# Another order of the same work on four engines in a two-layer graph network kernel

### What is the reference?

```python
h = maximum(layernorm(x), 0)
# layer 0: attention whose score depends on the row alone
h0 = h @ W;  s = h0 @ (a1 + a2);  e = leaky_relu(s, 0.2)
att = softmax(where(adj > 0, e[:, :, None], -9e15), axis=2)
x = x + elu(att @ h0)
h = maximum(layernorm(x), 0)
# layer 1: convolution branch, message branch, gated update
c = relu(bn1(conv1(h.T)));  c = bn2(conv2(c))          # conv2: 17 taps, pad 8
x_conv = relu(c + h.T).T
s = h @ w_se.T + b_se
A = exp(-squared_distance(s, s))                      # times a mask: adj
x_nmp = A @ relu(h @ w_msg.T + b_msg)
gi = concat([x_conv, x_nmp]) @ w_ih.T + b_ih;  gh = h @ w_hh.T + b_hh
r, z = sigmoid(gi_r + gh_r), sigmoid(gi_z + gh_z)
n = tanh(gi_n + r * gh_n)
x = x + (1 - z) * n + z * h
```

### What was edited?

No instruction is added, removed or altered. Only the lists of calls change their order, on GpSimd, TensorE, ScalarE and VectorE. The diff, cut to the places that matter here:

```diff
 # GpSimd
             constants()
-            pads()
             attention_vector()
             rstd(0, var0, var0_ready, rstd0, rstd0_ready)
             vectors()
+            pads()
+            row_kinds(0)
             rstd(1, var0, var0_ready, rstd0, rstd0_ready)
-            row_kinds(0)
...
             total(0)
-            mid_weights()
             shares(0)
+            conv2_sums(0)
             weigh(1)
             total(1)
-            conv2_sums(0)
+            row_kinds(2)
             shares(1)
             conv2_sums(1)
-            row_kinds(2)
             weigh(2)
             total(2)
             rstd(0, var1, var1_ready, rstd1, rstd1_ready)
+            mid_weights()
 # TensorE
             hidden_state(0)
-            spare(P_y[0], 2)
+            hidden_state(1)
             messages(0)
-            hidden_state(1)
             conv1(0)
             messages(1)
             conv1(1)
+            hidden(0, 2)
             hidden(0, 1)
-            hidden(0, 2)
-            hidden(0, 0)
-            conv2_parts(0, 0, 6)
-            features(0)
-            conv2_parts(0, 6, 8)
             pe.wait_ge(x1T_ready, 1)
             spare(P_conv2[0], 10)
+            conv2_parts(0, 0, 6)
+            hidden(0, 0)
+            features(0)
+            conv2_parts(0, 9, 11)
+            conv2_parts(0, 6, 8)
             hidden_state(2)
-            conv2_parts(0, 9, 11)
             distances(0)
+            conv2_parts(0, 11, 15)
             conv2_parts(0, 8, 9)
-            conv2_parts(0, 11, 15)
             messages(2)
             conv1(2)
             conv2_parts(0, 15, 20)
+            conv2_parts(0, 20, 22)
+            conv2_parts(0, 22, 24)
+            conv2_parts(0, 24, 26)
             aggregate(0, 0)
-            conv2_parts(0, 20, 22)
+            aggregate(0, 1)
+            conv2_parts(1, 0, 4)
             features(1)
...
 # ScalarE
             message(0)
+            conv2_high(3)
+            ih_weights()
+            conv2_high(4)
+            feature_rows(0)
+            conv2_residual(0)
             conv2_high(5)
-            feature_rows(0)
+            affinity(0, 0)
             hidden_state(2)
-            affinity(0, 0)
-            new_hidden(0)
             affinity(0, 1)
...
 # VectorE
             feature_low(0)
+            normalise(2, x1, mv1, rstd1, rstd1_ready, n1, n1_ready)
             conv2_low(3)
-            normalise(2, x1, mv1, rstd1, rstd1_ready, n1, n1_ready)
+            message_low(0)
+            conv2_low(4)
+            mask_affinity(0, 0)
+            conv2_low(5)
             hidden_low(2)
-            conv2_low(4)
-            message_low(0)
-            mask_affinity(0, 0)
             conv2_common(0)
             messages(2)
             messages(3)
-            conv2_low(5)
+            ih_weights()
+            affinity_low(0, 0)
             feature_high(1)
-            affinity_low(0, 0)
```

More of the change, by code:

```diff
@@ L508, in _ @@
             differences(0)
+            differences_low(0)
             rstd(2, var1, var1_ready, rstd1, rstd1_ready)
-            differences_low(0)
             mask_affinity(0, 1)
-            old_state(0)
             differences(1)
@@ L515, in _ @@
             mask_affinity(1, 1)
+            old_state(0)
             old_state(1)
@@ L718, in _ @@
             degrees(*graphs(0)[0])
+            neighbours(0)
             degrees(*graphs(1)[0])
-            neighbours(0)
-            project(0)
             pe.wait_ge(ident_ready, 1)
@@ L724, in _ @@
             neighbours(1)
+            project(0)
             degrees(*graphs(2)[0])
@@ L730, in _ @@
             spare(P_y[0], 5)
+            spare(P_y[0], 2)
+            project(2)
             residual(0)
-            project(2)
             hidden_state(0)
-            spare(P_y[0], 2)
+            hidden_state(1)
             messages(0)
-            hidden_state(1)
             conv1(0)
@@ L755, in _ @@
             conv2_parts(0, 15, 20)
+            conv2_parts(0, 20, 22)
+            conv2_parts(0, 22, 24)
+            conv2_parts(0, 24, 26)
             aggregate(0, 0)
-            conv2_parts(0, 20, 22)
+            aggregate(0, 1)
+            conv2_parts(1, 0, 4)
             features(1)
-            conv2_parts(0, 22, 24)
-            aggregate(0, 1)
-            conv2_parts(0, 24, 26)
+            conv2_parts(1, 9, 13)
+            conv2_parts(1, 4, 6)
             distances(1)
-            conv2_parts(1, 0, 4)
-            nmp_gate(0, 0)
             nmp_gate(0, 2)
-            conv_gate(0, 0)
             nmp_gate(0, 1)
             conv_gate(0, 1)
+            nmp_gate(0, 0)
+            conv_gate(0, 0)
+            hidden(1, 2)
+            residual(1)
             conv_gate(0, 2)
-            conv2_parts(1, 4, 6)
-            conv2_parts(1, 9, 13)
+            conv2_parts(1, 13, 17)
             conv2_parts(1, 6, 9)
             aggregate(1, 0)
-            conv2_parts(1, 13, 17)
             aggregate(1, 1)
             conv2_parts(1, 17, 26)
-            residual(1)
-            hidden(1, 2)
             hidden(1, 0)
+            hidden(1, 1)
             nmp_gate(1, 0)
@@ L783, in _ @@
             conv_gate(1, 2)
-            hidden(1, 1)
             nmp_gate(1, 1)
@@ L958, in _ @@
             front(0)
-            mid_weights()
             row_counts(0)
             sums_out(0)
+            front(1)
+            mid_weights()
             row_counts(1)
-            hh_weights()
-            front(1)
             weights(0)
             normalise(2)
+            front(2)
+            sums_out(1)
             weights(1)
             far_part(0)
-            sums_out(1)
-            front(2)
             row_counts(2)
             elu(0)
+            hh_weights()
             far_part(1)
+            weights(2)
             conv2_high(0)
@@ L976, in _ @@
             conv2_high(1)
-            weights(2)
             sums_out(2)
             conv2_high(2)
-            conv2_high(3)
             far_part(2)
+            residual(0)
             hidden_state(0)
-            residual(0)
             hidden_state(1)
             elu(2)
-            ih_weights()
             conv1_out(0)
-            conv2_residual(0)
-            conv2_high(4)
+            new_hidden(0)
             diff_high(0)
             message(0)
+            conv2_high(3)
[3 more added lines that the diff above has]
+            conv2_residual(0)
             conv2_high(5)
-            feature_rows(0)
+            affinity(0, 0)
             hidden_state(2)
-            affinity(0, 0)
-            new_hidden(0)
             affinity(0, 1)
             affinity_high(0, 0)
-            conv2_residual(1)
             conv1_out(1)
             affinity_high(0, 1)
+            diff_high(1)
             message(1)
-            diff_high(1)
+            aggregated(0)
+            conv2_out(0)
+            conv2_out(1)
             feature_rows(1)
-            aggregated(0)
             affinity(1, 0)
             affinity(1, 1)
-            conv2_out(0)
-            conv2_out(1)
+            reset_gate(0)
             affinity_high(1, 1)
-            reset_gate(0)
+            affinity_high(1, 0)
+            residual(1)
+            update_gate(0)
+            new_hidden(1)
             reset_gate(1)
-            update_gate(0)
-            affinity_high(1, 0)
             update_gate(1)
+            conv2_residual(1)
             new_state(0)
@@ L1020, in _ @@
             conv2_out(3)
-            residual(1)
-            new_hidden(1)
             reset_gate(2)
@@ L1285, in result @@
                 dve.scalar_tensor_tensor(x2T[:, t, c], gated_change[:, t, c], 0.5, old_sum[:, t, c], ALU.mult, ALU.add).then_inc(x2T_ready, 1)
+            statistics(0, x_sb, st0)
             constants()
-            statistics(0, x_sb, st0)
             moments(0, st0, mv0)
@@ L1292, in _ @@
             statistics(1, x_sb, st0)
-            mask(*graphs(0)[0])
             moments(1, st0, mv0)
             normalise(0, x_sb, mv0, rstd0, rstd0_ready, n0, n0_ready[0])
-            mask(*graphs(1)[0])
[L1297 to L1302, removed]
+            mask(*graphs(0)[0])
+            scores(0)
+            front_low(0)
+            statistics(2, x_sb, st0)
+            variance(1, mv0, var0, var0_ready)
+            moments(2, st0, mv0)
+            leaky(0)
+            variance(2, mv0, var0, var0_ready)
+            mask(*graphs(1)[0])
             normalise(1, x_sb, mv0, rstd0, rstd0_ready, n0, n0_ready[1])
-            leaky(0)
             leads(0)
-            mask(*graphs(2)[1])
             logits(0)
@@ L1311, in _ @@
             leads(1)
-            mask(*graphs(2)[0])
+            mask(*graphs(2)[1])
+            scores(2)
             inverse(0)
             logits(1)
-            scores(2)
+            mask(*graphs(2)[0])
+            front_low(2)
             attended(0)
+            grown(0)
             leaky(2)
+            leads(2)
             inverse(1)
-            grown(0)
```

(46 more changed lines are left out.)

### What did one profiled run look like?

One profiled execution on the slowest core, in us unless ns is written; L12 is line 12 of the kernel. 1 busy time (PEld: TensorE's weight loads), 2 busy tenths in 40 slices (PEclk: granted clock), 3 DMA queues, 4 the chain that ended last, 5 costly groups with the idle time before them and its releaser, 6 DMA issues.

```text
span 83.5 us, 1673 instructions; the slowest of 8 cores (81.0 to 83.5 us)
## 1 busy us (share of the span) xinstructions
PE 62.3 (75%) x408; PEld 57.8 (69%) x408; DVE 56.8 (68%) x184; ACT 41.5 (50%) x99; POOL 31.5 (38%) x68
## 2 busy tenths in 40 slices
PE   0000696999956679577999659999999999999800
PEld 0000685999945567367988359999899999989600
DVE  2062495789998879989029999937957655354660
ACT  0510307876499578654284594097357102084530
POOL 4201989978949003391004955701400000023000
PEclk9999999999999999999999985899999999999999
DMA  0989989600000000000000000000000000300003
GB/s 0 179 135 249 320 242 316 265 34 0 4 0 8 0 0 4 0 0 0 0 0 8 0 0 0 0 0 0 0 8 0 0 0 0 130 0 12 0 0 126
DMA packets 2602, 4.26 MB, mean 51 GB/s; under 512 B 288, under 2 KB 1568, under 8 KB 2592
## 3 DMA queue, kind: packets, MB, share of 16 engines
q1 hardware_dynamic: 2016, 3.35, 13.8%
q10 hardware_dynamic: 576, 0.79, 3.6%
HBM read 3.62 MB, written 0.52 MB: 50 GB/s over the span
## 4 chain that ended last, share of the span: by engine, by line
PE 48%; DVE 13%; issue 11%; POOL 10%; DMA 8%; ACT 4%; DVEq 1%; ACTq 1%; POOLq 0%
PE bank L652 8%; DMA att_sb<-att 8%; PE bank L654 7%; PE bank L653 7%; PE bank L522 6%; PE bank L523 5%; PE bank L524 5%; POOL rstd L409 3%; PE bank L529 3%; PE bank L610 2%; PE bank L572 2%; DVE w2L L1165 2%; PE bank L673 2%; DVE feat L1208 1%; DVE ms L1176 1%
## 5 line engine op out<-in xcount | busy, mean ns | idle before, releaser
L652 PE MATMUL bank<-diffH,w2H 128*128 128x256 f32 x34 | 10.5, 308 | 1.9 <-DVE w2L L1165 1.8
L654 PE MATMUL bank<-diffH,w2L 128*128 128x256 f32 x34 | 10.3, 302 | 0.0
L653 PE MATMUL bank<-diffL,w2H 128*128 128x256 f32 x34 | 10.1, 298 | 0.0
L480 POOL TENSOR_TENSOR x<-hT,zT 128x512 f32<-128x512 f32 x2 | 3.0, 1519 | 15.1 <-ACT zT L791 15.1
L652 PEld LDWEIGHTS bank<-diffH,w2H 128*128 128x128 f32 x34 | 7.0, 205 | 2.5 <-issue 2.5
L533 PE MATMUL bank<-att_sb,a_bc 128*128 128x128 f32 x2 | 0.8, 488 | 8.5 <-POOL a_bc L376 8.5
L654 PEld LDWEIGHTS bank<-diffH,w2L 128*128 128x128 f32 x34 | 7.0, 206 | 0.0
L653 PEld LDWEIGHTS bank<-diffL,w2H 128*128 128x128 f32 x34 | 7.0, 206 | 0.0
L474 POOL TENSOR_TENSOR aff<-aff,adjT_sb 128x512 f32<-128x512 f32 x2 | 2.6, 1290 | 11.5 <-ACT aff L912 11.5
L533 PEld LDWEIGHTS bank<-att_sb,a_bc 128*128 128x128 f32 x2 | 0.5, 313 | 8.5 <-issue 8.5
L652 PE MATMUL bank<-oddH,w2H 128*128 128x256 f32 x18 | 5.5, 303 | 1.0 <-DVE oddL L1156 1.0
(11 more groups left out here) (164 smaller groups left out, 219.8 us busy)
## 6 DMA issues: line engine op xcount, KB each, us to landing
w_raw<-conv2b SPq DMA_DIRECT2D x1, 576.0 KB, 11.9
adjT_sb<-adjT SPq DMA_DIRECT2D x2, 256.0 KB, 7.4
adjT_sb<-adjT ACTq DMA_DIRECT2D x2, 256.0 KB, 8.4
w_raw<-conv2a SPq DMA_DIRECT2D x1, 512.0 KB, 11.2
out<-c SPq DMA_DIRECT2D x4, 128.0 KB, 1.8
ih_raw<-ih SPq DMA_DIRECT2D x1, 384.0 KB, 12.0
x_sb<-tokens SPq DMA_DIRECT2D x1, 256.0 KB, 7.4
hh_raw<-hh SPq DMA_DIRECT2D x1, 192.0 KB, 10.0
```

The costliest lines, as they stand in the source:

```text
L480: pool.tensor_tensor(old_sum[:, t], hT[:, t], x1T[:, t], ALU.add).then_inc(old_sum_ready, 1)
L652: pe.matmul(result, w2H[:, k, :], mH[:, :, window], start=first, stop=False)
L653: pe.matmul(result, w2H[:, k, :], mL[:, :, window], start=False, stop=False)
L654: end = pe.matmul(result, w2L[:, k, :], mH[:, :, window], start=False, stop=last)
```

### How long did it take before?

| | |
|---|---|
| time, median of 3 runs | 84.43 us (84.22 to 84.89) |
| profiled execution: its own time | 85.06 us |
| span of its cores | 81.0 to 83.5 us |
| mean granted TensorE clock of its cores | 0.978 to 0.988 |
| busy, share of the slowest core's span | TensorE 75%, VectorE 68%, ScalarE 50%, GpSimd 38% |
| chain that ended last, by engine | TensorE 48%, VectorE 13%, issue 11%, GpSimd 10%, DMA 8% |

### What did the forecast say?

The prediction took TensorE, busy without a break from 49 to 79 us, as the bound; 1.5 + 0.6 + 0.9 - 0.8 - 0.5 + about 0.5 gave 2.2 us gained, so 82.2 us, range 80.3 to 84.7 us.

### What happened to the run time?

Run time went down by 4.1%.

The kernel after took 81.5 us (median of 4 runs, 80.58 to 81.94), the kernel before 84.5 us (84.22 to 84.89) beside it. The ratio is 0.9593, 95% interval 0.9537 to 0.965, which is 3.4 us of 84.5. Every ratio in this document is taken from the fast runs alone, as some executions of any kernel are in a slower state, while a median is of all runs; where the two differ, the ratio counts.

The account below looks back on a forecast made before the run.

Parts of the forecast that it names:

- Spares and hidden product into the waits: TensorE, ahead of the convolution and the feature transpose: spares and hidden product fill waits for oddL and feat, 1.5 us gained.
- The wait for w2L: TensorE's 1.8 us wait goes, VectorE making the last weight group sooner; conv1(2) may wait 1.2 us instead: 0.6 us gained.
- The clock: TensorE, 49 to 60 us: a shorter gap may spare slow time worth 1.8 us, counted by half: 0.9 us gained.
- lost to the pads: Layer 0, GpSimd: pads now come behind the vectors, when unit 0 waits for it: 0.8 us lost.
- won by unit 2: The earlier unit 2: about 0.5 us gained.
- VectorE fuller behind 49 us: Work that comes sooner finds VectorE fuller, at 8.95 of 11 us in 49 to 60 us: 0.5 us lost.

### Why was the prediction right, and where it was too small?

The prediction named 82.2 us, a range of 80.3 to 84.7 us and faster as the likely case; the kernel took 81.5 us. It forecast a gain of 2.2 us and 3.0 us came by the medians (84.5 to 81.5), 3.4 us by the ratio of 0.9593.

- **Cause of the outcome.** TensorE bounds the kernel from layer 1's convolution on, and the new orders let it run with almost no wait there. From the last matmul of conv1(1) to the end of the last matmul, with the same matmuls in both kernels, it took 46.3 us on five cores and 47.8 us on three before, and 42.7 us on six and 43.8 us on two after. Two groups of moves gain when made alone. One is on TensorE: ten spare matmuls and a hidden product put where it had waited for oddL (the low part of the convolution's input) and feat (the features for the distances). Alone in the kernel before they gave a ratio of 0.9843 (85.02 to 83.39 us by the medians). The other is the order of layer 1 on VectorE, ScalarE and TensorE together, alone 0.9867 (85.03 to 83.40 us). The product is 0.971; the kernel after has 0.9593.
- **The rest of the outcome, 1.2%.** It is about as large as the intervals of the two ratios. The traces show where it lies on the cores whose clock didn't fall. Of the 3.6 us there the three lists gave 0.6 us, the spares and the hidden product 1.4 us alone but 1.8 us when taken out of the kernel after. The 1.2 us that are left are the difference between the run with the three lists alone (45.7 us) and the kernel after without its spares' move (44.5 us on four cores, though 45.6 on four). Those two differ in layer 0, which left this stretch alone (42.7 us with it put back), in GpSimd's order of layer 1 and in a few moves of VectorE and two convolution groups on TensorE. Which of these does it was not isolated, and by their ratios, 0.9867 and 0.9841, the two runs don't differ.
- **Spares and hidden product into the waits: counted 1.5 us.** Right: 1.3 us by the ratio when done alone, and 2.6% when undone in the kernel after.
- **The wait for w2L, the low part of the last weight group: counted 0.6 us, because conv1(2) would wait 1.2 us for hTL, the low part of unit 2's state, instead.** This is the step that failed, in two ways. The new wait didn't come: the prediction kept VectorE's mask of the affinities, which stands ahead of hTL in the list, at its 1.79 us, but it took that long only beside GpSimd's mask, and in its new place it takes 0.69 us; hTL was done 0.7 us before TensorE read it. And the wait was no term by itself. With only VectorE's stretch around it reordered, the 1.8 us for w2L went, 1.8 us for affL (the low part of the masked affinities) came, and the time stood (84.93 against 85.02 us). Taken out of the kernel after, the same stretch cost 3.4 us of waiting and 6.7% of the time. Its price is that of the whole set of lists, 1.3% or 1.1 us with the clock, not that of one wait.
- **The clock: counted by half, 0.9 us.** The mechanism was right. Before, three of eight cores had a granted clock of 0.84 to 0.88 in 49 to 60 us, behind the 1.8 us wait, and took 1.5 us longer for it, where the prediction had 1.8 us as the full price; the time is that of the slowest core. After, and with the three lists, every core has a granted clock of 1.00 in that place. With the 0.6 us for w2L this makes 1.5 us counted for what the three lists measured as 1.1 us. That the sum is near is partly luck, as the reason of the first term was wrong.
- **Layer 0: 0.8 us lost to the pads, 0.5 us won by unit 2.** Nearly nothing in sum, and no run contradicts it: with layer 0's old orders in the kernel after the ratio was 0.9616, with the new ones 0.9593, and the interval is 1.3% wide to either side. The pads are in the trace (0.96 us, from 12.39 to 13.35 us on the core of the page). On cores whose first matmul comes after 8 us the way from it to the first transpose of layer 1's state grew from 18.4 to 18.9 us to 19.3 us on two, and to 20.5 us on a third, whose spares ran at half pace there. The way on from there to the first convolution part took 7.6 us with layer 0's old orders and 7.0 us or less with the new ones.
- **VectorE fuller behind 49 us: 0.5 us lost.** Missed, with the wrong sign on most cores. VectorE was busy for 8.95 us of 49 to 60 us on the slowest core before and for 5.49 us after, and over the whole span its busy time fell by 4.0 us with the same 184 instructions. Only two cores of eight wait there, 1.2 us for feat.

### What carries over to other kernels?

A wait that one move removes is worth its length only if the bounding engine finds its next inputs ready; look at the producers of the next three or four instructions too, on every engine, since in fixed lists one late call holds all behind it. Here VectorE's part of the new order gained nothing alone, two engines' parts lost 6.5%, and three gained 1.3%, so reorder the lists that feed one another together, and test them together. Take out of a list what stands ready behind a call that must wait (3.6 us on VectorE here), and put filler work into the waits rather than between real work.

### What did the runs show of the hardware?

**Instructions of VectorE can stand still beside a long one of GpSimd.** Two lines of the timelines of the kernel before, GpSimd's and VectorE's:

```profile
36.62 1.34 POOL L470 TENSOR_TENSOR diffL<-diff,diffH 128x544 fp32r<-128x544 f32 x1
...
36.80 1.18 DVE L1208 TENSOR_TENSOR feat<-nsq,feat 128x8 f32<-128x8 f32 x1
```

8 columns took 1.18 us and ended at 37.98 us, GpSimd's at 37.96. So it was on all eight cores, and after, with GpSimd's diffL done before it, the same instruction took 0.17 to 0.18 us on all eight. The Trainium skill, "SBUF — State Buffer", section "Who interferes with whom", says that the two engines share a pair of ports under an exclusive lock, and that a VectorE instruction with two SBUF inputs contends with a GpSimd one that reads SBUF; the trace agrees with its 1.18 against 0.17 us. But not all of that 1.0 us is won, and one input is enough: in the kernel after a cast of 24 columns that stands ahead of it runs beside diffL (36.53 to 37.89 us) instead.

```profile
37.09 0.84 DVE L1185 CAST feat<-ms 128x24 fp32r<-128x24 f32 x1
```

It took 0.18 us in the kernel before, and with the spares' move taken out of the kernel after TensorE still waited 0.7 us for feat of pair 0. The mask (1.79 to 0.69 us) and this L1208 make 2.1 of the 4.0 us that VectorE's busy time fell; the next largest falls (a lead of 4 columns from 1.24 to 0.17 us, an h0L from 1.31 to 0.42) are of instructions that ran beside a GpSimd one of 1.3 us or more as well. It doesn't show for GpSimd's small instructions: in the kernel after L1208 ran in 0.17 us within the 1.04 us of an rstd of GpSimd (38.59 to 39.63 us).

**The clock after a gap differs from core to core.** A stretch of 5 us from shortly before the end of the w2L wait in the kernel before, on core 0 and, below it, on core 2, where the same wait of 1.81 us ended 0.56 us sooner:

```profile
48.50:53.50 5.00, 4.47 (x25) 4.50 (x26) 4.79 (x13) 2.46 (x5) 3.63 (x3) 0.66 0.00 0
```

```profile
48.00:53.00 5.00, 4.53 (x38) 4.56 (x39) 4.79 (x13) 3.11 (x7) 3.70 (x3) 1.00 0.00 0
```

After the same gap one core had 25 matmul rows at 0.66 and the other 38 at 1.00. The Trainium skill, "TensorE: Matmul & The Clock Gate", section "What's actually happening", names two levels, 1.2 and 2.4 GHz, with the lower one as the state at rest. By an estimate from them a matmul of 256 columns takes 0.213 and 0.107 us; on core 0 the trace has 0.21 us from start to start behind the gap (49.55, 49.76, 49.98 us), which agrees, and 0.12 us ahead of it (43.60, 43.72, 43.84), which is somewhat more.

**A granted clock of 1.00 can stand beside half pace.** The 14 rows of spares in layer 0 of the kernel after, on core 2 and, below it, on core 4:

```profile
24.86 3.09 PE L529 MATMUL bank<-ident 128*128 128x128 f32 x14
```

```profile
20.10 1.72 PE L529 MATMUL bank<-ident 128*128 128x128 f32 x14
```

Both cores show a granted clock of 1.00 in the window of 20 to 28 us, yet core 2 took 3.09 us for what core 4 did in 1.72 us. It was the slowest core of that execution, 80.0 us against a median of 77.2. The Trainium skill, "TensorE: Matmul & The Clock Gate", section "Seeing it yourself", warns that the clock events of a trace have been seen to be unreliable; the two durations here bear that out, and in such a place they decide.
